# Last batch group of a fused four-layer kernel: down-projections in f32r passes by column halves, gate store reordered

**Profile.** One profiled execution on the slowest core, in us unless ns is written; L12 is line 12 of the kernel. 1 busy time (PEld: TensorE's weight loads), 2 busy tenths in 40 slices (PEclk: granted clock), 3 DMA queues, 4 the chain that ended last, 5 costly groups with the idle time before them and its releaser, 6 DMA issues.

```text
span 232.8 us, 2838 instructions
## 1 busy us (share of the span) xinstructions
PE 223.8 (96%) x850; PEld 135.6 (58%) x850; DVE 178.6 (77%) x427; ACT 147.5 (63%) x252; POOL 45.6 (20%) x41
## 2 busy tenths in 40 slices
PE   8899999978989999999999999999999999999994
PEld 8585464553554746557465746557475756475752
DVE  3897989999798957979488957979487967842544
ACT  2877886821967478555878478565878468425741
POOL 0001323622402431032402322023401330000000
PEclk9999999999999999999999999999999999999999
DMA  6970091000460048002720048002630048003811
GB/s 187 341 276 1 11 339 51 0 0 0 140 236 0 13 132 301 2 0 84 262 100 3 1 138 307 0 3 76 226 146 0 0 141 302 5 0 109 309 47 49
DMA packets 10129, 25.25 MB, mean 108 GB/s; under 512 B 1408, under 2 KB 3456, under 8 KB 9984
## 3 DMA queue, kind: packets, MB, share of 16 engines
q1 hardware_dynamic: 9680, 24.78, 30.9%
q10 hardware_dynamic: 432, 0.27, 0.4%
HBM read 22.42 MB, written 2.62 MB: 108 GB/s over the span
## 4 chain that ended last, share of the span: by engine, by line
PE 63%; DVE 21%; DMA 6%; issue 5%; ACT 4%; SPq 1%; DVEq 0%; POOL 0%; ACTq 0%; POOLq 0%
PE bank L1019 16%; PE bank L986 8%; PE bank L885 7%; PE bank L886 7%; PE bank L887 7%; DVE h_gated L653 5%; DMA gates<-gate_dram 3%; PE bank L891 3%; PE bank L913 3%; PE two_banks L913 2%; DMA gate_dram<-gate_T 2%; DVE h_shared L643 2%; PE two_banks L1028 2%; PE two_banks L927 2%; DVE forget_norm L476 2%
## 5 line engine op out<-in xcount | busy, mean ns | idle before, releaser
L1019 PE MATMUL bank<-h_gated,w_down 128*128 128x512 f32 x128 | 62.8, 599 | 1.3 <-DVE h_gated L653 1.0
L885 PE MATMUL bank<-x_hi,w_hi 128*128 128x512 f32 x105 | 58.0, 552 | 0.6 <-DVE h_shared L643 0.6
L346 ACT ACTIVATE bank<-bank 128x512 f32<-128x512 f32 x56 | 32.7, 590 | 25.9 <-PE bank L887 25.3
L653 DVE TENSOR_TENSOR h_gated<-bank,gates 128x512 f32<-128x512 f32 x56 | 37.4, 683 | 12.2 <-ACT bank L346 6.1
L265 ACT ACT_TABLE_LOAD x34 | 43.6, 1283 | 1.3 <-PEq L1147 0.7
L886 PE MATMUL bank<-x_hi,w_lo 128*128 128x512 f32 x105 | 41.7, 397 | 0.0
L887 PE MATMUL bank<-x_lo,w_hi 128*128 128x512 f32 x105 | 41.4, 395 | 0.0
L1019 PEld LDWEIGHTS bank<-h_gated,w_down 128*128 128x128 f32 x128 | 23.4, 189 | 19.0 <-issue 8.9
L335 ACT ACTIVATE silu<-bank 128x512 f32<-128x512 f32 x24 | 14.2, 597 | 28.6 <-PE bank L887 25.7
L986 PE MATMUL bank<-h_shared,w_down 128*128 128x512 f32 x64 | 30.8, 603 | 0.6 <-DVE h_shared L643 0.6
L885 PEld LDWEIGHTS bank<-x_hi,w_hi 128*128 128x128 f32 x105 | 19.8, 188 | 15.4 <-issue 11.2
(11 more groups left out here) (131 smaller groups left out, 297.7 us busy)
## 6 DMA issues: line engine op xcount, KB each, us to landing
gates<-gate_dram SPq DMA_DIRECT2D x32, 512.0 KB, 5.7
out_T<-out_sb SPq DMA_DIRECT2D x7, 256.0 KB, 2.0
x_all<-in_xT SPq DMA_DIRECT2D x1, 1280.0 KB, 8.9
u_in<-in_uD SPq DMA_DIRECT2D x8, 128.0 KB, 3.1
x_all<-in_xT SPq DMA_DIRECT2D x3, 256.0 KB, 4.2
w_raw<-in_r1T SPq DMA_DIRECT2D x1, 512.0 KB, 5.8
w_down<-in_r2T SPq DMA_DIRECT2D x1, 512.0 KB, 6.9
gate_dram<-gate_T SPq DMA_DIRECT2D x8, 64.0 KB
```

The source lines that it names most:

```text
L346: nc.scalar.activation(UP[e][:], UP[e][:], ACT.Gelu).then_inc(gelu_ready, 1)
L653: tt(h_gated[k % NH][:], UP[e][:], gates[g % 2][:, e * N:(e + 1) * N], ALU.mult).then_inc(h_gated_ready, 1)
L885: nc.tensor.matmul(out, w_hi[:, w, :], hi, start=True, stop=False)
L1019: nc.tensor.matmul(ACC[:], w_down[:, SU + e, :], h_gated[k % NH][:], start=False, stop=(e == E - 1))\
```

**Starting point.**

| What | Before |
|---|---|
| Median of 3 runs (lowest to highest) | 234.95 us (234.75 to 236.95) |
| Profiled execution: its time, its span | 234.57 us, 232.8 us |
| TensorE busy over the span | 223.8 us (96%) |
| VectorE, ScalarE, GpSimd busy | 178.6, 147.5, 45.6 us |
| Granted TensorE clock | 1.00 in every stretch read |
| Windows 211 to 217, 217 to 223, 223 to 228 us: TensorE busy | 6.00, 6.00, 5.00 us |
| The same windows: VectorE busy | 1.38, 4.60, 1.15 us |
| The same windows: ScalarE busy | 2.83, 4.15, 1.76 us |
| Last group, ScalarE table load after the last SiLU (one load: 1.28 us) | starts at 212.72 us |
| Last group, four output copies of an older group on ScalarE | 1.27 us |
| Last group, one up-projection of 512 columns, three products in line | 0.70 us |
| Last group, gates land for the first routed expert | VectorE starts at 217.46 us |

**Reference program.**

```python
x = x + gated_recurrence(x, cond, W_f, W_i, W_h)      # sigmoids, normalised gates, two cumulative sums
x = x + moe(x, cond)                                  # below
x = x + gelu(x @ W.T + fc_bias + lowrank(x, fside) + cond)
x = x + mask * x                                      # mask from cond and a token index

def moe(x, t):
    for e in range(2):                                # shared experts, 256 hidden features each
        shared += (silu(x @ s_w1[e].T) * (x @ s_w3[e].T)) @ s_w2[e].T
    gates = top-2 of 8 from sigmoid([x, t] @ W_router.T)
    for e in range(8):                                # routed experts, 128 hidden features each
        routed += (gelu(x @ r_w1[e].T) @ r_w2[e].T) * gates[:, e]
    return (shared / 2 + routed) / 4
```

**Modification.** In the last group (index 7) ten of the twelve down-projections, the four shared and experts 1 to 6, become three f32r products, and each is made in two halves of 256 columns, which accumulate in two banks. Experts 0 and 7 stay whole f32, in halves too. ScalarE rounds each of the ten inputs to its high part and VectorE subtracts to get the low part; the ten weight tiles are split in three pieces during groups 3 to 6. For experts 3 to 7 all of the first half comes before all of the second half. The residual, the gain and the final linear product follow by halves. The last group's gates are stored and spread ahead of the store of group 5's output, whose copies on ScalarE move from after the second SiLU to behind the table load for GELU; the short TensorE products ahead of the final linear product are gone.

```diff
+LAST_G = GROUPS - 1
+LAST_SPLIT = tuple(range(SU)) + tuple(SU + e for e in range(1, E - 1))
+LAST_SLOTS = 6
+WEIGHT_PIECES = ((0, 4), (4, 7), (7, 10))
+FIRST_PIECE = 3
...
+        own_hi = [sb(f"own_hi{p}", [128, N], F32R) for p in range(2)]
+        own_lo = [sb(f"own_lo{p}", [128, N], F32R) for p in range(2)]
+        old_gates = gates[1 - LAST_G % 2][:].bitcast(F32R)
+        last_hi = [old_gates[:, 2 * p * N:(2 * p + 1) * N] for p in range(4)] + [t[:] for t in own_hi]
+        last_lo = [old_gates[:, (2 * p + 1) * N:(2 * p + 2) * N] for p in range(4)] + [t[:] for t in own_lo]
...
-        LAST = (LINEAR, bank[6], bank[0], bank[1])
+        LAST = (LINEAR, bank[0], bank[1], bank[2])
+        ACC_HALVES = (ACC[:, 0:HALF], ROUTE[:, 0:HALF])
...
-            for g in range(2, GROUPS):
+            for g in range(2, GROUPS - 1):
                 store(g - 2)
-                if g + 1 < GROUPS:
-                    load_lowrank(g + 1)
+                load_lowrank(g + 1)
                 spread_gates(g)
+            spread_gates(GROUPS - 1)
+            store(GROUPS - 3)
             store(GROUPS - 2)
...
-                    if s == 1 and g >= 2:
+                    if s == 1 and 2 <= g < LAST_G:
                         output(g - 2)
+                    if s % 2 and g == LAST_G:
+                        last_high(s - 1)
+                        last_high(s)
...
+            def down_high(p):
+                a, b = WEIGHT_PIECES[p]
+                if p == 0:
+                    act.wait_ge(down_loaded, 32)
+                nc.scalar.activation(down_hi[:, a:b], w_down[:, LAST_SPLIT[a]:LAST_SPLIT[b - 1] + 1], ACT.Copy)\
+                    .then_inc(down_split, 1)
+
+            def last_high(n):
+                tile = LAST_SPLIT[n]
+                if n == 0:
+                    act.wait_ge(h_gated_ready, E * LAST_G)
+                if n >= LAST_SLOTS:
+                    act.wait_ge(last_down_mm, n - LAST_SLOTS + 1)
+                if tile < SU:
+                    act.wait_ge(h_shared_ready, SU * LAST_G + tile + 1)
+                    source = h_shared[:, tile, :]
+                else:
+                    k = E * LAST_G + tile - SU
+                    act.wait_ge(h_gated_ready, k + 1)
+                    source = h_gated[k % NH][:]
+                nc.scalar.activation(last_hi[n % LAST_SLOTS], source, ACT.Copy).then_inc(last_hi_ready, 1)
...
+                if g == LAST_G:
+                    output(g - 2)
                 for e in range(E):
                     gelu(g, e)
+                    if g == LAST_G and e >= 2:
+                        last_high(SU + e - 2)
                     if e == 1 and g >= 1:
                         linear(g - 1)
+                    if e == 5 and FIRST_PIECE <= g < FIRST_PIECE + len(WEIGHT_PIECES):
+                        down_high(g - FIRST_PIECE)
...
+            def down_low(p):
+                a, b = WEIGHT_PIECES[p]
+                dve.wait_ge(down_split, 2 * p + 1)
+                tt(down_lo[:, a:b], w_down[:, LAST_SPLIT[a]:LAST_SPLIT[b - 1] + 1], down_hi[:, a:b].bitcast(F32), ALU.subtract)\
+                    .then_inc(down_split, 1)
+
+            def last_low(n):
+                tile = LAST_SPLIT[n]
+                dve.wait_ge(last_hi_ready, n + 1)
+                if n >= LAST_SLOTS:
+                    dve.wait_ge(last_down_mm, n - LAST_SLOTS + 1)
+                source = h_shared[:, tile, :] if tile < SU else h_gated[(E * LAST_G + tile - SU) % NH][:]
+                tt(last_lo[n % LAST_SLOTS], source, last_hi[n % LAST_SLOTS].bitcast(F32), ALU.subtract).then_inc(last_lo_ready, 1)
...
+                if 0 <= g - 1 - FIRST_PIECE < len(WEIGHT_PIECES):
+                    down_low(g - 1 - FIRST_PIECE)
...
+                else:
+                    last_low(0)
+                    last_low(1)
                 shared(g, 2)
                 if nxt:
                     residual1(g + 1)
                 shared(g, 3)
+                if not nxt:
+                    last_low(2)
+                    last_low(3)
+
+            def last_experts():
+                expert(LAST_G, 0)
+                expert(LAST_G, 1)
+                expert(LAST_G, 2)
+                last_low(SU)
+                expert(LAST_G, 3)
+                last_low(SU + 1)
+                residual3(LAST_G - 1)
+                for e in range(4, E):
+                    expert(LAST_G, e)
+                    last_low(SU + e - 2)
...
+            def last_residual2(h):
+                dve.wait_ge(acc_half, h + 1)
+                nc.vector.scalar_tensor_tensor(x2[:, side(h)], ACC_HALVES[h], 1.0 / 4, x1[LAST_G % 2][:, side(h)],
+                                               ALU.mult, ALU.add).then_inc(last_x2_ready, 1)
...
+            dve.wait_ge(linear_mm, LAST_G)
+            last_residual2(0)
+            last_gain(0)
+            last_gain(1)
+            last_residual2(1)
+            last_gain(2)
+            last_gain(3)
+            dve.wait_ge(out_ready, LAST_G)
+            for j in range(GB):
+                last_output(j)
...
+            def last_split_down(n, h, stop=False):
+                pe.wait_ge(last_hi_ready, n + 1)
+                hi, lo = last_hi[n % LAST_SLOTS][:, side(h)], last_lo[n % LAST_SLOTS][:, side(h)]
+                nc.tensor.matmul(ACC_HALVES[h], down_hi[:, n, :], hi, start=(n == 0), stop=False)
+                nc.tensor.matmul(ACC_HALVES[h], down_lo[:, n, :], hi, start=False, stop=False)
+                pe.wait_ge(last_lo_ready, n + 1)
+                return nc.tensor.matmul(ACC_HALVES[h], down_hi[:, n, :], lo, start=False, stop=False)
+
+            def last_whole_down(e, h):
+                k = E * LAST_G + e
+                pe.wait_ge(h_gated_ready, k + 1)
+                return nc.tensor.matmul(ACC_HALVES[h], w_down[:, SU + e, :], h_gated[k % NH][:, side(h)], start=False,
+                                        stop=(e == E - 1))
+
+            def last_shared_down(s):
+                if s == 0:
+                    pe.wait_ge(x2_ready, LAST_G)
+                    pe.wait_ge(score_rows_ready, GROUPS)
+                    pe.wait_ge(down_split, 2 * len(WEIGHT_PIECES))
+                last_split_down(s, 0)
+                last_split_down(s, 1).then_inc(last_down_mm, 1)
+
+            def last_linear(j):
+                pe.wait_ge(last_x2_ready, j // 2 + 1)
+                nc.tensor.matmul(LAST[j][:, 0:S], w_eff[LAST_G % 2][:, j * S:(j + 1) * S], x2[:, j * S:(j + 1) * S],
+                                 start=True, stop=True).then_inc(last_linear_mm, 1)
+
+            def last_step():
+                g = LAST_G
+                shared_up(g, 1)
+                linear(g - 1)
+                shared_up(g, 2)
+                shared_up(g, 3)
+                last_shared_down(0)
+                last_shared_down(1)
+                up(g, 0)
+                up(g, 1)
+                last_shared_down(2)
+                last_shared_down(3)
+                up(g, 2)
+                up(g, 3)
+                up(g, 4)
+                last_whole_down(0, 0)
+                last_whole_down(0, 1).then_inc(down_mm, 1)
+                up(g, 5)
+                last_split_down(SU, 0)
+                last_split_down(SU, 1).then_inc(down_mm, 1)
+                up(g, 6)
+                last_split_down(SU + 1, 0)
+                last_split_down(SU + 1, 1)
+                up(g, 7)
+                for h in range(2):
+                    for n in range(SU + 2, len(LAST_SPLIT)):
+                        last_split_down(n, h)
+                    last_whole_down(E - 1, h).then_inc(acc_half, 1)
+                pe.wait_ge(x3_ready, LAST_G)
+                for j in range(GB):
+                    last_linear(j)
...
-            for g in range(GROUPS):
+            for g in range(LAST_G):
                 step(g)
-            pe.wait_ge(x3_ready, GROUPS - 1)
-            keep_clock(1)
-            last = GROUPS - 1
-            for j in range(GB):
-                pe.wait_ge(last_x2_ready, j // 2 + 1)
-                nc.tensor.matmul(LAST[j][:, 0:S], w_eff[last % 2][:, j * S:(j + 1) * S], x2[:, j * S:(j + 1) * S],
-                                 start=True, stop=True).then_inc(last_linear_mm, 1)
+            last_step()
```

More of the change, by code:

```diff
@@ L55, in build @@
         w_down = sb("w_down", [128, SU + E, 128])
+        down_hi = sb("down_hi", [128, len(LAST_SPLIT), 128], F32R)
+        down_lo = sb("down_lo", [128, len(LAST_SPLIT), 128], F32R)
         w_lin = sb("w_lin", [128, 2 * S])
@@ L172, in build @@
         expert_mm, gelu_ready, h_gated_ready, down_mm = sem("expert_mm"), sem("gelu_ready"), sem("h_gated_ready"), sem("down_mm")
+        down_split, last_hi_ready, last_lo_ready = sem("down_split"), sem("last_hi_ready"), sem("last_lo_ready")
+        last_down_mm, acc_half = sem("last_down_mm"), sem("acc_half")
         x2_ready = sem("x2_ready")
@@ L858, in _, with last_gain, last_output @@
                 start(g)
-                experts(g)
```

(17 more changed lines are left out.)

**Predicted.** TensorE was taken to bound the last group, waiting on VectorE's late low parts: it ends at 229.4 against 227.98 us (+1.4), the tail saves 0.5, so +0.9 us. Forecast 235.7 us, range 234.2 to 236.8.

**Effect.** Run time went up by 0.96%.

The changed kernel takes 237.51 us (median of 22 runs, 235.67 to 239.8) against 235.0 us (22 runs, 233.67 to 236.95). The ratio is 1.0096, with a 95% interval of 1.0075 to 1.0116: it is about 2.3 us slower. The ratio leaves out two of the 22 executions of the changed kernel, 239.6 and 239.8 us, which lay over 1.5% above its fastest.

What follows compares the result with a forecast made beforehand.

Steps and rivals of the forecast that it cites:

- which engine ends the group: Last group, from 219.1 us: VectorE has six gated products, six subtractions and a residual, 7.8 us; last low part near 226.9.
- the work behind the last low part, at full clock: TensorE, end of last group: 0.55 us for the first half's end, about 1.9 for the second half, ending near 229.4.
- the step from TensorE's waits to its speed: Last group: low part ready near 226.9 us, then TensorE's remaining 0.55 and about 1.9 us, with no slower clock priced.
- the smaller terms: Last group and tail: 1.0 us of TensorE time back, tail 0.5 shorter, first GELU near 216.5, middle-group weight splits free.
- the ten down-projections give back: TensorE, last group: six products about 0.76 us against 0.86 for a whole f32 down-projection; ten save only 1.0 us.
- The output copies of group 5: ScalarE, ahead of the last group's GELUs: table load and output copies come first, so the first GELU starts near 216.5 us.
- The weight splits in the middle groups: Middle groups: the splits of the weight tiles fall into idle time and cost nothing.
- The sum: Whole kernel: +1.4 us for TensorE's later end and -0.5 for the tail, so +0.9 us and 235.7 us.
- The strongest other side named: Last group: both elementwise engines keep up, TensorE's 1.0 us and the tail's 0.5 are won, 233.4 us; no separate chance given.

**Why the prediction failed on the size.**

**The main cause.** Splitting the six routed down-projections gave ScalarE six more copies and VectorE six more subtractions in the last 8 us, and they feed TensorE too slowly. TensorE waits, its clock falls to 1.2 GHz, and the whole second column half then runs at half speed behind the last low part. With nothing split the kernel took 234.45 us, with only the four shared down-projections split 234.14, with all ten 237.51. With all ten split and eight useless products in TensorE's gaps, which kept the clock at 1.00, it took 235.93 us. In the traces the second half of the last residual starts 3.4 us later in the group than the first half did before (24.4 against 21.0); with the gaps filled it is 1.8 us later. So the clock is 1.6 us of it, and the late elementwise work with a second half queued behind it is the rest.

**Right: which engine ends the group.** The prediction said that VectorE would be packed from the third gated product on with six products, six subtractions and a residual, 7.8 us. The trace shows exactly these thirteen operations without a gap for 7.90 us (219.56 to 227.46), each 0.68 us long and 0.60 apart. The Trainium skill's page "VectorE: DVE Perf Modes", in its section on the trn2 errata, gives (N + 151) / 0.96 ns for an fp32 `tensor_tensor`, 691 ns at 512 elements; the trace agrees with 680 to 690 for one, but shows 600 from one start to the next.

**Close: the work behind the last low part, at full clock.** It was put at 0.55 us for the end of the first half and about 1.9 for the second half. With the gaps filled, at full clock, it took 2.75 us from the last low part to the second residual, 0.3 more than the 2.45 of the sum. The second half took 1.86. The end of the first half took 0.81 instead of 0.55, since the product that follows a wait took 0.38 us. By the prediction's own price of 0.13 us a product the second half would have been 2.0 us (twelve products, and 0.43 for half of an f32 one); the forecast 1.9 is near the measured 1.86 because a price too high and a sum too low cancel.

**Wrong: the step from TensorE's waits to its speed.** The prediction took every product of the second half at the full clock and gave nothing to the waits themselves. The gaps were in its own sum: the last low part came at 226.9 us, and a TensorE with 1.0 us less work than before had to wait on the way there. In the changed kernel TensorE is busy 3.28 of the 5.00 us from 223 to 228, against 5.00 before; the granted clock then goes to 0.50 and the products go from 0.12 to 0.21 us apart. From the last low part to the second residual it takes 4.32 us instead of 2.75: 1.57 us. The Trainium skill's page "TensorE: Matmul & The Clock Gate", section "Wait — 56ns, not 53.3ns?", has products start N / 1.2 ns apart when the array is cold (1.2 GHz) and N / 2.4 + 2.5 ns when warm (2.4 GHz), so by estimate 213 and 109 ns at 256 columns; the trace's 0.21 agrees and its 0.12 is a little above. The same page's section "Loop structure matters more than you think" has TensorE go cold with a long DMA wait between every matmul. The trace differs: the clock fell with waits for VectorE, none of them longer than 0.57 us.

**Mis-sized: the smaller terms.** A 256-column product takes 0.12 us, not 0.13, so the ten down-projections give back 1.5 us of TensorE time (six products at 0.12 us in place of 0.86), not 1.0. Behind the second residual half the kernel needs 0.6 us less than it needed behind the residual before, not 0.5. The output copies of group 5, 1.29 us of ScalarE ahead of the first GELU, were counted in the forecast start of that GELU at 216.5 us (it started at 216.97, in a trace that entered the group 0.4 us later than the one before). With the old order put back, copies first and gates behind them, only 0.3 us came back in the chain, since the gates then arrive late. The weight splits in the middle groups were forecast to cost nothing, and no cost of them shows: of the 0.4 us by which the changed kernel enters the last group later, 0.3 is there at 44.6 us, ahead of any of them. Single traces differ by up to 2 us at this point, so a cost of some tenths can't be ruled out.

**The sum.** The prediction was +0.9 us, 235.7 us, with an upper end of 236.8; from the 234.95 us that it started from, +0.9 would be 235.85. With the gaps filled and the clock at 1.00 the kernel is 0.0038 of 235, 0.9 us, above the kernel before, with an interval from 0.2 to 1.6, and 1.2 us above it in the traces (27.0 against 25.8 us from the first product of the group's step to the end). So the rest of the sum held to some 0.3 us, and the exact 0.9 is partly luck. With the clock's 1.6 us it is 2.5, and 2.3 to 2.5 was measured. The strongest other side named was that the elementwise engines keep up and TensorE ends early, 233.4 us; no run came there, the nearest being 234.14 with the routed split gone.

**What stays open.** How much of the 1.6 us each single execution pays. Of the 20 executions of the changed kernel behind the ratio, 11 had a mean clock of 0.993 or less; with the gaps filled it was 1 of 12, with the old store order 7 of 8. The mean over a whole execution can't tell a fall ahead of the second half from one behind the last product, but a mean of 0.999 or more leaves no room for the fall seen in the traces. Five executions of the changed kernel had such a mean, and their median was 236.92 us (235.67 to 237.93), against 237.47 for the eleven and 235.85 for the eleven with filled gaps and such a mean. If the clock were all of the difference, these five should lie near 235.9. Five executions that spread over 2.3 us don't settle it. So the 1.6 us is shown for the traces, and that the filled gaps bring down the median by 1.4 to 1.6 us is measured, but not that all of this goes by way of the clock. The fall itself was seen in both traces of the changed kernel and in the trace with the old store order.

**What to carry to other kernels.**

Work that a faster product needs from other engines must be counted on those engines in the stretch where it falls: here 0.15 us of TensorE was bought with about 0.6 us each of two engines that had room in the shared stage and none in the routed one. Where a sum lets TensorE wait repeatedly ahead of a dense stretch, price that stretch at half speed as well, and give it real work in the gaps: multiplying both halves of experts 3 to 5 as soon as each input was there took 235.42 us in place of 237.47. Finishing one column half first shortened what follows the last down-projection by 0.6 us, but with a late last input the whole second half queued behind it, and at full clock this put the second residual 0.8 us later than with both halves done early (22.86 against 22.02 us).

**What the runs showed of the hardware.**

- TensorE's clock fell to 0.50 after a stretch in which it was busy 2.27 of 4 us in short bursts (longest wait for a low part 0.57 us), and stayed at 0.50 while it was busy without a gap for over 3 us (228 to 231). Two f32 products of 128 columns in each gap, busy 4.75 of 5.00 us, kept it at 1.00, and so did real products in the gaps, busy 4.54 of 5.00 us.
- An f32r product stood 0.12 us behind the last one at 256 columns and 0.23 at 512, so halving the columns cost nothing measurable, though every product reloads its weights.
- VectorE's own order can hold back work whose input is ready: with both halves done early the second residual stands at 230.15 us in the chain, right behind two gain operations (0.48 us together), though TensorE's last product for it had ended by 229.88.
